# First product's operands built eight row tiles at a time on three engines, with the second group's first comparisons moved behind them

**Profile.** One profiled execution on the slowest core, in us unless ns is written; L12 is line 12 of the kernel. 1 busy time (PEld: TensorE's weight loads), 2 busy tenths in 40 slices (PEclk: granted clock), 3 DMA queues, 4 the chain that ended last, 5 costly groups with the idle time before them and its releaser, 6 DMA issues. The chain is left out here.

```text
span 1493.0 us, 27639 instructions
## 1 busy us (share of the span) xinstructions
PE 1249.5 (84%) x8473; PEld 878.1 (59%) x8473; DVE 1217.4 (82%) x2351; ACT 608.2 (41%) x967; POOL 503.1 (34%) x273
## 2 busy tenths in 40 slices
PE   6399989998899999899989866688779787978554
PEld 3288878887788888788866655433233233323122
DVE  6989979986888888677764547789898999989996
ACT  6545545553011111222222362447545634663432
POOL 0000000000932222122100001377766857676882
PEclk9699999999899999999989988799999999999998
DMA  7389989995688888587765446487767867777882
GB/s 260 106 312 355 351 298 347 351 349 210 246 283 295 294 292 293 201 268 256 245 225 180 156 158 225 150 272 270 251 226 254 301 212 260 254 256 258 264 305 83
DMA packets 99964, 379.58 MB, mean 254 GB/s; under 512 B 11948, under 2 KB 25014, under 8 KB 91702
## 3 DMA queue, kind: packets, MB, share of 16 engines
q1 hardware_dynamic: 95720, 376.72, 73.2%
q10 hardware_dynamic: 4176, 2.10, 0.5%
HBM read 342.56 MB, written 36.21 MB: 254 GB/s over the span
## 5 line engine op out<-in xcount | busy, mean ns | idle before, releaser
L611 POOL TENSOR_TENSOR s2T<-feat,adjt 128x1024 f32<-128x1024 f32 x128 | 382.5, 2989 | 333.3 <-DVE feat L634 174.8
L444 PE MATMUL PS<-mT,idf 128*128 128x512 f32 x510 | 255.0, 630 | 107.5 <-DVE mT L647 107.5
L654 DVE TENSOR_TENSOR_SCAN y<-PS,state,s2T 128x1024 f32<-128x1024 f32 x128 | 300.0, 2344 | 24.7 <-ACT PS L536 24.7
L444 PEld LDWEIGHTS PS<-mT,idf 128*128 128x128 f32 x510 | 92.8, 195 | 259.7 <-DVE mT L647 173.3
L536 ACT ACTIVATE PS<-y2b,Aneg 128x1024 f32<-128x1024 f32 (+1 forms) x128 | 141.8, 1116 | 155.1 <-DVE y L654 153.7
L647 DVE TENSOR_TENSOR mT<-y,adjt 128x1024 f32<-128x1024 f32 x127 | 166.9, 1314 | 11.7 <-PE PS L444 11.7
L1673 DVE SCALAR_TENSOR_TENSOR adjt<-adjt 128x1024 f32<-128x1024 f32 (+1 forms) x96 | 157.6, 1642 | 16.6 <-DVE xn L1684 7.5
L1187 PE MATMUL PS<-y,s1T 128*128 128x262 f16 x1024 | 136.2, 281 | 30.5 <-DVE y L1541 23.0
L1399 ACT ACTIVATE rstd<-mv,sc 128x1 f32<-128x1 f32 x96 | 28.3, 295 | 310.7 <-DVE mv L1679 310.7
L1384 ACT ACTIVATE mT<-PS 128x1024 fp8e4<-128x1024 bf16 x128 | 124.3, 1024 | 24.5 <-PE PS L1173 24.2
L1264 PE MATMUL PS<-y,s1T 128*128 128x256 f16 x1024 | 129.2, 290 | 0.0
(11 more groups left out here) (238 smaller groups left out, 1676.0 us busy)
## 6 DMA issues: line engine op xcount, KB each, us to landing
adjt<-scratch_bc SPq DMA_DIRECT2D x256, 512.0 KB, 4.7
adjt<-in_adj_dram SPq DMA_DIRECT2D x32, 2048.0 KB, 10.5
adjt<-in_adj_dram SPq DMA_DIRECT2D x32, 1024.0 KB, 5.1
mT<-scratch_mT SPq DMA_DIRECT2D x64, 512.0 KB, 4.5
adjt<-in_adj_dram SPq DMA_DIRECT2D x64, 512.0 KB, 4.7
scratch_mT<-mT SPq DMA_DIRECT2D x32, 512.0 KB, 10.7
scratch_s1T<-s1T SPq DMA_DIRECT2D x32, 512.0 KB, 9.1
s1T<-scratch_s1T SPq DMA_DIRECT2D x32, 512.0 KB, 3.6
```

Of the source, the lines that this page charges most:

```text
L444: ins = p.matmul(PS[:, sums_at(h) + b, :], idf[:], hC[i % NHC][:, b * BANK:(b + 1) * BANK], start=False, stop=(n == DS - 1))
L611: g.tensor_tensor(dBu[:, i % 2, :], half(dtu4, a, h), BC[:, i % NB, 0, :], ALU.mult).then_inc(S["m_dBu"], 1)
L654: v.tensor_tensor_scan(hh[:, i % 4, :], decay(i), dBu[:, i % 2, :], state[:, i:i + 1], ALU.mult, ALU.add).then_inc(S["m_h"], 1)
```

**Timings so far.**

- time, median of 3 runs: 1504.27 us (1502.78 to 1505.53)
- profiled execution, its own time: 1494.77 us
- its span: 1493.0 us
- TensorE busy: 1249.5 us (84%)
- VectorE busy: 1217.4 us (82%)
- ScalarE busy: 608.2 us (41%)
- GpSimd busy: 503.1 us (34%)
- granted TensorE clock 40 to 60 us / 80 to 100 us: 0.50 / 1.00

**Reference program.**

```
feat_1 = x @ a[:F];  feat_2 = x @ a[F:]
e = leaky_relu(feat_1 + feat_2.T, 0.2)
U = softmax(where(adj > 0, e, -9e15), axis=1)      # 4096 x 4096
prop_u = U @ x                                     # the first product
rowsum = sum(U * 0.5 * U, axis=1)
...                                                # U @ feat, then a GCN layer, a Mamba layer, a distance layer
x = layernorm(x + layer(x)), four times
```

**Modification.** GpSimd, in eight instructions of eight tiles, multiplies `xs` with the broadcast column factor in f32 into two buffers that are free at that time (`raws`). ScalarE rounds eight tiles at a time from there to f16, in eight instructions for 64; VectorE subtracts the rounded value from the f32 product, in eight instructions for 64. The half for `y1` now stands between the and and the xor of step 0, the half for `y2` behind the xor, and the first eight comparisons of group 1 behind that. The semaphore counts of the waits follow.

```diff
+        raws = [feat, y1b[:, :, :].rearrange("p t d -> p (t d)").bitcast(F32).rearrange("p (t d) -> p t d", d=D)]
+        eights = [slice(t, t + 8) for t in range(0, NT, 8)]
...
@@ TensorE, step
-                            p.wait_ge(S["s_y0"], 8 * g + 8)
+                            p.wait_ge(S["s_y0"], g + 1)
...
-                            p.wait_ge(S["s_y0"], NT + j + 8)
+                            p.wait_ge(S["s_y0"], len(eights) + j // 8 + 1)
...
@@ GpSimd, behind the all-reduce
+            g.wait_ge(S["s_y0a"], 1)
+            for k in range(2):
+                for r in eights:
+                    g.tensor_tensor(raws[k][:, r, :], xs[:, r, :], Es[:, k, r].unsqueeze(2).broadcast_to([P, 8, D]), ALU.mult).then_inc(S["s_raw"], 1)
...
@@ ScalarE, high
-                s.wait_ge(S["s_y0a"], 1)
                 for k, y in ((0, y1), (1, y2)):
-                    for t in range(NT):
-                        s.activation(y[:, t, 0:D], xs[:, t, :], ACT.Copy, scale=Es[:, k, t:t + 1]).then_inc(S["s_init"], 1)
+                    for n, r in enumerate(eights):
+                        s.wait_ge(S["s_raw"], k * len(eights) + n + 1)
+                        s.activation(y[:, r, 0:D], raws[k][:, r, :], ACT.Copy).then_inc(S["s_init"], 1)
...
@@ VectorE
-            def firstlow():
-
-                for k, y in ((0, y1), (1, y2)):
-                    for t in range(NT):
-                        v.wait_ge(S["s_init"], k * NT + t + 1)
-                        v.scalar_tensor_tensor(out=y[:, t, COLS:COLS + D], in0=xs[:, t, :], scalar=Es[:, k, t:t + 1], in1=y[:, t, 0:D], op0=ALU.mult, op1=ALU.subtract).then_inc(S["s_y0"], 1)
+            def firstlow(k, y):
+
+                for n, r in enumerate(eights):
+                    v.wait_ge(S["s_init"], k * len(eights) + n + 1)
+                    v.tensor_tensor(y[:, r, COLS:COLS + D], raws[k][:, r, :], y[:, r, 0:D], ALU.subtract).then_inc(S["s_y0"], 1)
...
@@ VectorE, step
-                if static is None or static < NT - 4:
+                def over_next():
...
                     compare(1 - g, q)
+                if static is None or 0 < static < NT - 4:
+                    over_next()
...
                     v.tensor_tensor(blocks(s1w, par), blocks(mw, par), overw[g][:, :, q * 32:(q + 1) * 32], ALU.bitwise_and).then_inc(S["a_s1"], 1)
+                    if static == 0:
+                        firstlow(0, y1)
                     v.wait_ge(S["a_s1"], it + 1)
                     v.tensor_tensor(s2w[:, par, :], mw[:, par, :], s1w[:, par, :], ALU.bitwise_xor).then_inc(S["a_s2"], 1)
-                if static == 0:
-                    firstlow()
+                    if static == 0:
+                        firstlow(1, y2)
+                        over_next()
```

More of the change, by code:

```diff
@@ L210, in build @@
         S = {n: sem(n) for n in (
-            "pad", "s_f2d", "s_f1d", "f1_0", "f1_1", "s_flag", "s_x0", "s_x1", "s_x2", "s_x3", "s_a", "s_w1", "s_w", "s_id", "s_tr0", "s_xT", "s_f", "s_fc", "s_red", "s_ex", "s_exd", "s_y0", "s_y0a", "s_init",
+            "pad", "s_f2d", "s_f1d", "f1_0", "f1_1", "s_flag", "s_x0", "s_x1", "s_x2", "s_x3", "s_a", "s_w1", "s_w", "s_id", "s_tr0", "s_xT", "s_f", "s_fc", "s_red", "s_ex", "s_exd", "s_y0", "s_y0a", "s_raw", "s_init",
             "v_chain", "t_chain", "a_chain", "g_chain", "p_w",
```

**Effect.** New time over old: 1.0100, so slower.

The changed kernel takes 1518.55 us (median of four runs, 1517.56 to 1522.44) against 1504.3 us, a ratio of 1.0100 with a 95% interval of 1.0079 to 1.0121: 14.3 us slower by the medians, 12 to 18 us by the interval. Its profiled execution took 1519.42 us, its span is 1517.6 us.

The account below looks back on a forecast made before the run. VectorE was taken to bound the opening, with TensorE full after the and of tile 1. 15.2 us inserted minus 7.1 us saved gives 8.1 us later, about 7 us with some overlap: 1511 us, range 1501 to 1515.

Parts of the forecast that it names:

- VectorE and GpSimd exclude each other, also for the comparisons: Opening: the 24 comparisons take turns with GpSimd's multiplications, so nearly all of their 15.2 us enters VectorE's stream.
- two places of the old trace: Beside multiplications ending at 377.90 and 387.46 us, VectorE's xor took 2.58 us instead of 1.22, a 128-element TENSOR_SCALAR 1.04.
- the sum for the opening: VectorE's opening: 15.2 us inserted minus 7.1 us saved, 8.1 us later; about 7 us with some small operations overlapping GpSimd.
- 15.2 us inserted: Opening, from 33 us: eight GpSimd multiplications of 1.90 us each, nearly all of it added to VectorE's stream.
- 7.1 us saved: VectorE's opening: 64 subtraction instructions of 16.89 us become eight of 1.22 us, together 9.8 us.
- about 7 us: Expected net delay from the opening: the 8.1 us sum, less some small operations overlapping with GpSimd.
- From there on TensorE is full, so what moves that and moves the end: After VectorE's and of tile 1 ends at 74.83 us, TensorE has no gaps, so that and's delay reaches the end.
- The rival forecast for the other side: Opening: comparisons run unhindered beside GpSimd, products are ready in time, the 7.1 us saving arrives whole: 1497 us; faster: chance 0.2.

**Why the prediction was right in direction and wrong in size.**

The forecast was 1511 us, with a range of 1501 to 1515 us; measured were 1518.55 us against 1504.3 us before.

**Right: VectorE and GpSimd exclude each other, also for the comparisons.** The forecast took from two places of the old trace that GpSimd's multiplications and VectorE's operations take turns, and expected the 24 comparisons at the start to pay for it. They did: 19.32 us instead of 9.59, and two small products beside them 1.90 and 1.86 us instead of 0.19 and 0.23. Each of the eight GpSimd multiplications held up one VectorE operation until it ended. With only the eight multiplications added to the old kernel, their results unused, the time rose by 12.4 us (1512.11 against 1499.66). The Trainium skill, SBUF — State Buffer, section "SBUF: two separate sides", states such an exclusive lock held for a whole instruction by a VectorE operation of two inputs from SBUF or in a two-port mode. The rows agree for the two small products, which have two such inputs; the comparisons have one, and that they run in a two-port mode no run here shows.

**Nearly right: the sum for the opening.** Forecast were 15.2 us inserted and 7.1 us saved, 8.1 us. VectorE paid 13.07 us, since in the 16.0 us that the multiplications took it also finished eight operations of its own, 2.8 us of work; the eight subtractions took 9.26 us, so 7.63 us were saved. The bitwise and of tile 1, which releases TensorE's work on that tile, ended 5.45 us later (80.28 against 74.83 us), near the "about 7 us" of the forecast.

**Wrong: "From there on TensorE is full, so what moves that and moves the end".** The step that failed is that everything behind the opening was taken as unchanged and only shifted; a cost there was put at nothing without a reason. TensorE was not full even in the first product: in the old trace it stands for 5.0 us, from 212.4 to 217.4 us, behind a 5.7 us wait of VectorE at its loop branch, and in the changed kernel for 2.8 us; of the 5.45 us of delay 4.1 us were left at that product's end. The larger error lies further on. The change takes 57 instructions out of VectorE's stream ahead of its loops, 56 of them the subtractions, and that moves the code of those loops. In the Mamba stage VectorE's branch to its loop's second pass then had no next instruction for 6.7 us (less than 0.4 us before), and soon after none for another 3.5 us, with four packets of code fetched about that time and no semaphore wait that the profile shows. VectorE, which first worked off what it had, stood idle for 6.7 us. With what followed, 2.3 us more of waiting for TensorE at a granted clock of 0.50, this stretch took 9.1 us more. The idle time was much the same without the multiplications (6.4 us) and with them held back (6.6 us), and absent when they were added to the old kernel. Putting 57 instructions that do nothing into an idle moment of VectorE before 24 us removed it in both kernels that were tried: the changed kernel fell from 1.0100 to 1.0048 of before (7.3 us over, 1508.88 against 1501.58), and the one without the multiplications from 6.7 us over before to 6.0 us under.

The Trainium skill, Runtime: NRT & Kernel Launch, section "Instruction fetch mechanics", states that a taken branch to a target outside the pages of code an engine holds has to wait for a fetch. The 6.7 us between the branch and the first instruction of its target, and the fetches in that time, agree, though the profile does not say for which engine they were; the same branch with the loop in its old place goes through in less than 0.4 us.

**The account.** The main cause of the outcome is two costs of like size. With the code in its old place, the multiplications cost 13.3 us (1508.88 against 1495.62 us, run side by side) and the rest of the change gains 6.0 us: 7.3 us net. The moved code costs the other half, 7.0 us of the 14.3 (14.3 - 7.3). The halves are rough: by the intervals of the ratios the moved code costs 3 to 12 us here and 9 to 18 us with the multiplications left out, where the times say 12.7 us; the 9.1 and 8.8 us that this stretch lost in the traces fit the first and lie at the edge of the second. The rival forecast for the other side, the gain arriving whole, needed the comparisons to run unhindered; even then the shifted code would have eaten it: with the multiplications left out the kernel was still 6.7 us slower than before.

**Open.** Between the end of the first product and the first scan the changed kernel loses another 3.9 us (4.1 to 8.0 us), in small steps; with the idle instructions 3.0 us, without the multiplications 3.4 us, with the multiplications held back none. A part of it goes with the code's place as well: twelve passes of the loop at about 650 to 750 us took 98.0 us in each of the three changed kernels without idle instructions and 96.7 to 96.8 us in the other five traces. Why the rest arises was not settled, nor why the wait at the first product's branch was 4.5 us with only the multiplications added to the old kernel, where the code lies one instruction further on. Which of the 57 places in the stream are good ones was not tried either.

**What to carry to other kernels.**

Work moved to GpSimd beside a busy VectorE is not parallel work: price it as if its whole length were inserted into VectorE's stream (here 13.1 of 15.2 us were). Whether it is free where VectorE waits for others was not tried. And in a program with loops, a change of an engine's instruction count ahead of them is a change of its own; before a result is put down to the edit, look for waits that name no releaser behind the branches, and pad the count back to tell the two apart.

**What the runs showed of the hardware that was not expected.**

An operation's size does not decide whether it is held up: beside a GpSimd product a TENSOR_TENSOR on one element per partition took 1.81 us instead of 0.16, a TENSOR_SCALAR of 128x5 took 1.58 us instead of 0.17 and one of 128x32 1.72 us instead of 0.24, while a TENSOR_SCALAR of 128x1 took its usual 0.15 us beside such a product and two MEMSETs of 128x32 their 0.09 us. The engines took turns one by one: each product of about 1.9 us let one comparison of 0.40 us through, and the four products that ran beside comparisons alone took 8.18 us together, hardly more than four undisturbed ones (7.6 us), so VectorE bears nearly all of the waiting.

Taking out instructions changed waits at loop branches in both directions. At the first loop behind them the wait went from 5.7 to 3.5 us; about 1050 us later, in a stage that the change does not touch, a branch that had gone through in less than 0.4 us took 6.7.
